# Mixing with four column frequencies per matmul, spectra kept by frequency, and x loaded by two queues

## The chip, the cores and the metric

The kernel runs on all 8 cores of one Trainium2 chip, with one image of the batch on each core and no exchange between them. The metric is the device time in microseconds (us) of the slowest core. Of the kernel before, three runs gave a median of 342.95 us (341.99 to 343.47).

## The reference

Two layers, each with a group normalization, a spectral convolution and a residual. Cut to what is computed:

```python
x = x + L0(gn(x))          # x: 8 images, 32 channels, 512 x 512, float32
x = x + L1(gn(x))
# gn: 16 groups of 2 channels, mean and variance over channels and pixels
# L0: the lowest 32 x 32 frequencies (rows ky 0..31, columns kx 0..31)
Wc  = einsum('or,rijc->oijc', proj, coeff_real + 1j*coeff_imag)
out = einsum('bcij,oijc->boij', rfftn(x)[:, :, :32, :32], Wc)
y   = irfftn(zero-padded out)
# L1: 12 column frequencies; rows 0..11 with w1, the last 12 rows with w2
lo = einsum('bixy,ioxy->boxy', x_ft[:, :, :12, :12],  w1)
hi = einsum('bixy,ioxy->boxy', x_ft[:, :, -12:, :12], w2)
```

The kernel mixes channels of x with the coefficients first and applies `proj` after it. The statistics of the second normalization come from the energy of the spectra, not from another pass over pixels.

## The kernel before, in words

One core has 32 channels of 1 MB each. Its program is written out by hand for each engine. Order within an engine is the order of the code, engines wait for each other by semaphores, and loops are unrolled. It has four stages.

1. **First pass.** SyncE loads the channels (`load_x`), 21 of them ahead. TensorE takes the row transform of a pair (`row_transform`), ScalarE copies it, TensorE turns it and takes the column transform (`turn_rows`, `col_transform`), and `take` forms the spectra, which ScalarE copies into `spec`, channel by channel with the 32 kx inside. VectorE and ScalarE sum squares.
2. **Mixing.** The 32 ky are eight blocks of four. Weights of a block are 1 MB of coefficients (real, then imaginary), loaded by `load_w0`: partitions 0 to 63 on SyncE's queue, 64 to 127 on ScalarE's, in groups; those of blocks 0 to 4 before mixing and of 5 to 7 behind `s_mix`. VectorE transposes them in 32 x 32 squares (`turn_w0`), ScalarE scales x's spectra of that block into `xbd` (`scale_x`), and TensorE mixes (`mix`). Between the blocks, `own_spectra` and `own_input1` select x's share of layer 1's input from `spec`, `added_spectra` and `added_input1` add the share of layer 0's output, and energies are summed.
3. **Layer 1.** `inverse_input0` prepares the inverse row transform, `layer1` multiplies 144 frequencies, and `inverse_input1` turns the result.
4. **Output.** For each of 32 channels TensorE takes both inverse transforms, VectorE adds them to x in place and ScalarE's queue stores. 18 channels stayed on the chip; the other 14 are loaded again by SyncE, three after mixing blocks 5, 6 and 7, two after layer 1, and nine behind stores.

The old mixing of a block is two passes (real and imaginary weights) over 32 kx; each matmul has 32 stationary columns and goes to the 32 PSUM partitions of column group kx % 4:

```python
for kx in range(K0):
    j, at = kx % 4, 64 * (kx // 4) + 8 * b
    last = nc.tensor.matmul(ymix[b][32 * j:32 * j + 32, at:at + 8],
                            tile[:, w_at + C * kx:w_at + C * kx + C],
                            view(xbd, 512 * (b % 2) + 16 * kx + 1 - f, [[4, 4], [1, 2]]), ...)
```

Of the kernel before, what the change touches and what calls it, by code (L numbers as in the profile page):

```python
# [15 lines left out]
K0 = 32  # L16
K1 = 12
# [15 lines left out]
    "mean": 1, "share": 1, "block": 4, "block_neg": 4, "first_half": 1, "not_first": 1, "swap": C, "quarter": 32,  # L33
    "pick": 2 * K0, "pick0": 2 * K0, "arr": 4 * 2 * K1, "arr0": 4 * 2 * K1, "pair_sum": P,
# [20 lines left out]
def constants():  # L55
# [19 lines left out]
    for q in range(4):  # L75
        for b in range(NB):
# [15 lines left out]
            for ri in range(2):  # L92
                col = 8 * b + 2 * q + ri
                put("pick", row_of(q, RE + ri, b), col, 1)
                put("pick0", row_of(q, RE + ri, b), col, np.sqrt(0.5) if col == 0 else 1)
    for i in range(2):
        put("center", z(i, COS, 0), row_of(0, RE, 0), -0.5)
        put("mean", z(i, COS, 0), 0, 1 / GROUP)
    for m in range(K1):
        q, b = m % 4, m // 4  # L100
        values = [(row_of(q, RE, b), 1), (row_of(q, IM, b), 1), (row_of(q, NEG_IM, b), 1), (row_of(q, RE, b), 1)]
        high = [row_of(n // 8, HIGH, n % 8) for n in (2 * m, 2 * m + 1)]
        values += [(high[0], 1), (high[1], 1), (high[1], -1), (high[0], 1)]
        for n, (row, v) in enumerate(values):
            col = 2 * K1 * (n // 2) + 2 * m + n % 2
            put("arr", row, col, v)
            put("arr0", row, col, 0.5 * v)
    t[:, AT["share"]] = 1 / GROUP
    t[:, AT["block"]:AT["block"] + 4] = part[:, None] // 32 == np.arange(4)
    t[:, AT["block_neg"]:AT["block_neg"] + 4] = -t[:, AT["block"]:AT["block"] + 4]  # L110
    t[:, AT["first_half"]] = np.where(part < 32, 0.5, 1)
# [4 lines left out]
    t[:, AT["quarter"]:AT["quarter"] + 32] = np.where(np.arange(32) < 2, 0, 0.5)  # L116
# [72 lines left out]
def two_layers(nc, x, coeff_re, coeff_im, proj, w1_re, w1_im, w2_re, w2_im, table, col_inv, out):  # L189
# [4 lines left out]
    with ctx:  # L194
# [39 lines left out]
        ymq = sb("ymq", 32)  # L234
# [7 lines left out]
        proj_neg = sb("proj_neg", P)  # L242
# [16 lines left out]
        ymix = [pa[:, 0:512]] * 4 + [m1[:, :]] * 2 + [pa[:, 512:1024]] * 2  # L259
# [54 lines left out]
        s_xbd = sem("s_xbd")  # L314
        s_tr = sem("s_tr")
# [7 lines left out]
        s_ymq = sem("s_ymq")  # L323
        s_ymd = sem("s_ymd")
        s_sx = sem("s_sx")
        s_ea = sem("s_ea")
        s_yl = sem("s_yl")
        s_tot = sem("s_tot")
# [19 lines left out]
        def loaded(c, half=1):  # L348
            if c == C - 1:
                return s_last[half], 16  # L350
            return s_x[c % NS], 16 * (c // NS + 1)

# [29 lines left out]
        def _(sp):  # L382
            def load_x(c):
                if c >= NS:
                    before = (c - NS) // 2 + 1
                    sp.wait_ge(s_fa, before)
                    sp.wait_ge(s_sqa, 2 * before)
                    sp.wait_ge(s_sqd, 2 * before)
                if c < C - 1:
                    sp.dma_start(xbuf(c % NS), xv[c]).then_inc(s_x[c % NS], 16)  # L390
                else:
                    for n in range(2):
                        part = slice(1024 * n, 1024 * n + 1024)
                        sp.dma_start(xbuf(c % NS)[:, part], xv[c][:, part]).then_inc(s_last[n], 16)
# [41 lines left out]
        def _(pe):  # L436
# [78 lines left out]
            def moments():  # L515
                pe.wait_ge(s_projs, 9)
# [5 lines left out]
            def own_spectra():  # L522
                pe.wait_ge(s_spec, 3)
                for kx in range(K0):
                    j = kx % 4
                    last = nc.tensor.matmul(sx[32 * j:32 * j + 32, 64 * (kx // 4):64 * (kx // 4) + 64],
                                            view(spec, kx, [[K0, C]]), con("pick" if kx else "pick0"),
                                            start=(kx < 4), stop=False, skip_group_check=True)
                last.then_inc(s_xsel, 1)

            def own_input1():
                for kx in range(K1):
                    for arr in range(4):
                        last = nc.tensor.matmul(lin[32 * arr:32 * arr + 32, 24 * kx:24 * kx + 24],
                                                view(spec, kx, [[K0, C]]),
                                                con("arr" if kx else "arr0", 24 * arr, 24),
                                                start=(kx == 0), stop=False, skip_group_check=True)
                last.then_inc(s_lx, 1)
# [7 lines left out]
            def mix(b):  # L546
                pe.wait_ge(s_xbd, 4 * (b + 1))
                for f in range(2):
                    pe.wait_ge(s_tr, 2 * b + f + 1)
                    tile, w_at = w0_part(b, f)  # L550
                    for kx in range(K0):
                        j, at = kx % 4, 64 * (kx // 4) + 8 * b
                        last = nc.tensor.matmul(ymix[b][32 * j:32 * j + 32, at:at + 8],  # L553
                                                tile[:, w_at + C * kx:w_at + C * kx + C],
                                                view(xbd, 512 * (b % 2) + 16 * kx + 1 - f, [[4, 4], [1, 2]]),
                                                start=(b in (0, 4, 6) and f == 0 and kx < 4), stop=(f == 1), skip_group_check=True)
# [21 lines left out]

            def added_input1():
                pe.wait_ge(s_ymq, 1)  # L580

                def rows_of(arr, col, dims):
                    return view(lin, col, dims, 32, 32 * arr)

                def lhs(t, j):
                    return t[:, 32 * j:32 * j + 32]

                def add(dst, left, right):
                    return nc.tensor.matmul(dst, left, right, start=False, stop=False, skip_group_check=True)

                for j in range(4):
                    k0 = 1 if j == 0 else 0
                    n, col, at = 3 - k0, 2 * K1 * (4 * k0 + j), 64 * k0
                    add(rows_of(0, col, [[96, n], [1, 24]]), lhs(proj_bd, j),
                        view(ym, at, [[64, n], [1, 24]]))
                    add(rows_of(1, col, [[96, n], [2, K1]]), lhs(proj_neg, j),
                        view(ym, at + 1, [[64, n], [2, K1]]))
                    add(rows_of(1, col + 1, [[96, n], [2, K1]]), lhs(proj_bd, j),
                        view(ym, at, [[64, n], [2, K1]]))
                pos, neg, cen = (t[0:32, 0:32] for t in (proj_bd, proj_neg, proj_c))  # L600
                add(rows_of(0, 0, [[1, 24]]), pos, ymq[0:32, 0:24])
                add(rows_of(1, 0, [[2, K1]]), neg, view(ymq, 1, [[2, K1]], 32))
                add(rows_of(1, 1, [[2, K1]]), pos, view(ymq, 0, [[2, K1]], 32))
# [436 lines left out]
```

## Time and profile before

| | us |
|---|---|
| median of three runs | 342.95 |
| the profiled execution, own time | 343.03 |
| its span (slowest core, core 6) | 341.2 |
| spans of the 8 cores | 334.1 to 341.2 |
| TensorE matmul busy | 241.2 (71%) |
| VectorE busy | 168.5 (49%) |
| ScalarE busy | 99.2 (29%) |
| moved by DMA | 94.64 MB, mean 277 GB/s |

### The profile page before, as it was taken

The page shows a single profiled execution, that of the slowest core. Times are in us where ns is not written, and L with a number is a line of the kernel's source. Part 1 is how long each engine was busy: PE and PEld are TensorE (multiplying, and loading weights), DVE is VectorE, ACT ScalarE, POOL GpSimd, SP SyncE. Part 2 cuts the span into 40 slices and gives each one's busy share as a digit, 9 for nine tenths or more (in the row PEclk, how much of TensorE's full clock was granted, in tenths as well). Part 3 has the DMA queues.
Part 4 walks back from the last instruction along what each step waited for, and adds up shares of the span by engine and source line. Part 5 has one row for each costly group of instructions (what it writes and reads, how often), then busy time and mean ns, then how long its engine had stood idle before and what let it go on. Part 6 is the DMA issues. An engine that isn't in the chain of part 4 may idle for free.

```text
span 341.2 us, 6116 instructions; the slowest of 8 cores (334.1 to 341.2 us)
## 1 busy us (share of the span) xinstructions
PE 241.2 (71%) x2564; PEld 135.1 (40%) x2564; DVE 168.5 (49%) x260; ACT 99.2 (29%) x201; POOL 3.5 (1%) x12
## 2 busy tenths in 40 slices
PE   0569799889998923553624889999999599994000
PEld 0114334335334523553524745545555254552000
DVE  0222442533536207783000018999999589997000
ACT  1235845645745111713500111121121112110000
POOL 1000000000000000000000000000000000000000
PEclk9979989999999975555555559999999979999555
DMA  6999999999999998645794357999999999999993
GB/s 167 323 333 339 345 337 334 334 339 342 329 350 246 204 194 174 134 131 123 187 275 133 123 164 260 304 313 332 327 337 313 316 391 339 348 355 350 348 362 138
DMA packets 15323, 94.64 MB, mean 277 GB/s; under 512 B 2240, under 2 KB 2368, under 8 KB 5568
## 3 DMA queue, kind: packets, MB, share of 16 engines
q1 hardware_dynamic: 8896, 55.33, 52.9%
q10 hardware_dynamic: 6400, 38.93, 34.9%
q8 instruction: 20, 0.33, 0.5%
q14 instruction: 7, 0.06, 0.1%
HBM read 60.70 MB, written 33.55 MB: 276 GB/s over the span
## 4 chain that ended last, share of the span: by engine, by line
DMA 23%; PE 22%; issue 20%; DVE 14%; SPq 9%; ACT 3%; ACTq 1%; DVEq 0%
DMA xres<-in_x_dram 20%; DVE xres L983 11%; SPq L390 8%; PE pa L439 4%; PE pa L553 3%; DMA xres<-n_L_conv_coeff_imag_dram 3%; PE pb L655 2%; ACT xbd L727 1%; PE m L633 1%; DVE gs L975 1%; PE pb L613 1%; PE m L553 1%; PE m L669 1%; ACTq L801 1%; DVE w L983 1%
## 5 line engine op out<-in xcount | busy, mean ns | idle before, releaser
L439 PE MATMUL pa<-xres,const 128*64 128x512 f32 x256 | 69.0, 651 | 22.3 <-DMA xres<-in_x_dram 22.1
L884 DVE SCALAR_TENSOR_TENSOR junk_d<-xres 128x1024 bf16<-128x1024 f32 x34 | 41.6, 1225 | 73.1 <-DMA xres<-in_x_dram 72.5
L727 ACT ACTIVATE gs<-pb 128x512 fp32r<-128x512 f32 x32 | 19.5, 608 | 89.5 <-PE m L670 28.0
L655 PE MATMUL pb<-spec,zall 112*32 112x512 f32 x256 | 37.9, 668 | 0.7 <-issue 0.7
L439 PEld LDWEIGHTS pa<-xres,const 128*64 128x64 f32 x256 | 18.6, 145 | 49.7 <-issue 49.3
L736 ACT ACTIVATE junk_a<-xres 128x1024 bf16<-128x1024 f32 x30 | 31.6, 1055 | 7.1 <-DMA xres<-in_x_dram 6.6
L983 DVE TENSOR_TENSOR xres<-t,xres 128x512 f32<-128x512 f32 x40 | 25.7, 684 | 1.8 <-PE t L670 1.5
L975 DVE TENSOR_TENSOR gs<-pb,gs 64x512 fp32r<-64x512 f32 x32 | 22.2, 695 | 8.2 <-ACT gs L727 7.3
L983 DVE TENSOR_TENSOR xres<-m,xres 128x512 f32<-128x512 f32 x40 | 25.7, 684 | 0.3
L983 DVE TENSOR_TENSOR xres<-pa,xres 128x512 f32<-128x512 f32 x40 | 25.7, 684 | 0.3
L936 DVE STREAM_TRANSPOSE xres<-xres 128x1024 f32<-128x1024 f32 x12 | 14.2, 1220 | 17.4 <-DMA xres<-n_L_conv_coeff_real_dram 16.1
L727 ACT ACTIVATE xbd<-turn,sv 32x96 f32<-32x96 f32 x32 | 14.7, 460 | 27.2 <-DVE turn L929 12.0
L481 PEld LDWEIGHTS pb<-const,turn 128*128 128x128 f32 x128 | 15.5, 191 | 13.3 <-issue 10.5
L669 PE MATMUL pa<-ci_hi,gs 128*128 128x512 f32 x42 | 17.6, 419 | 4.2 <-DVE gs L975 3.6
L669 PE MATMUL m<-ci_hi,gs 128*128 128x512 f32 x42 | 18.1, 432 | 1.8 <-DVE gs L975 1.1
L669 PE MATMUL t<-ci_hi,gs 128*128 128x512 f32 x44 | 18.7, 426 | 0.6
L553 PE MATMUL pa<-xbd,xres 128*32 128x8 f32 x640 | 10.5, 202 | 12.2 <-issue 9.4
L481 PE MATMUL pb<-const,turn 128*128 128x64 f32 x128 | 17.7, 281 | 1.4 <-ACT turn L727 1.4
L727 ACT ACTIVATE turn<-pa 128x512 f32<-128x512 f32 x16 | 9.6, 597 | 29.3 <-PE pa L439 29.3
L670 PE MATMUL t<-ci_lo,gs 128*128 128x512 f32 x44 | 17.4, 396 | 0.0
L670 PE MATMUL m<-ci_lo,gs 128*128 128x512 f32 x42 | 16.9, 403 | 0.0
L670 PE MATMUL pa<-ci_lo,gs 128*128 128x512 f32 x42 | 16.7, 397 | 0.0
(111 smaller groups left out, 209.0 us busy)
## 6 DMA issues: line engine op xcount, KB each, us to landing
xres<-in_x_dram SPq DMA_DIRECT2D x43, 1024.0 KB, 32.9
out_dram<-xres ACTq DMA_DIRECT2D x28, 1024.0 KB, 30.2
w<-in_x_dram SPq DMA_DIRECT2D x2, 1024.0 KB, 7.6
out_dram<-xres ACTq DMA_DIRECT2D x4, 512.0 KB, 4.7
out_dram<-w ACTq DMA_DIRECT2D x2, 1024.0 KB, 30.5
xres<-in_x_dram SPq DMA_DIRECT2D x2, 512.0 KB, 33.9
xres<-n_L_conv_coeff_real_dram SPq DMA_DIRECT2D x8, 128.0 KB, 3.5
xres<-n_L_conv_coeff_imag_dram SPq DMA_DIRECT2D x8, 128.0 KB, 4.9
```

What stands on the lines that cost most here:

```text
L390: sp.dma_start(xbuf(c % NS), xv[c]).then_inc(s_x[c % NS], 16)
L439: return nc.tensor.matmul(fa[s % 2][64 * i:64 * i + 64, :], con("row_dft", 64 * j, 64), xres[:, at:at + W], start=(j == 0), stop=(j == NJ ...
L481: last = nc.tensor.matmul(zb[:, 0:2 * K0], cols[:, P * w:P * w + P], con("col_dft", 64 * w, 64), start=(w == 0), stop=(w == NW - 1))
L553: last = nc.tensor.matmul(ymix[b][32 * j:32 * j + 32, at:at + 8], tile[:, w_at + C * kx:w_at + C * kx + C], view(xbd, 512 * (b % 2) + 16 * ...
L655: last = nc.tensor.matmul(g_rows[q % 2][32 * t:32 * t + 32, :], lhs, row_inv[0:INV_K, H * (t % 2):H * (t % 2) + H], start=True, stop=True)
L669: nc.tensor.matmul(yb[u % NY], lhs, ci_hi[:, :], start=True, stop=False)
L670: nc.tensor.matmul(yb[u % NY], lhs, ci_lo[:, :], start=False, stop=True).then_inc(s_y, 1)
L727: return nc.scalar.activation(dst, src, ACT.Copy, scale=scale)
L736: nc.scalar.activation(junk_a[:, :].bitcast(BF16), xres[:, at:at + 1024], ACT.Square, accum_out=sq[:, NP * n + s:NP * n + s + 1]).then_inc ...
L884: nc.vector.scalar_tensor_tensor(junk_d[:, :].bitcast(BF16), xs, 1.0, xs, ALU.mult, ALU.mult, accum_out=sq[:, col:col + 1]).then_inc(s_sqd, 1)
L975: nc.vector.tensor_tensor(low, g_rows[q % 2][64:128, :], low.bitcast(FP32), ALU.subtract)\
L983: nc.vector.tensor_tensor(xs, yb[u % NY], xs, ALU.add).then_inc(s_add, 1)
```

## The change

- **Mixing.** One matmul takes the weights of four kx at once, 128 stationary columns, against the x spectra of the same four kx, 32 moving columns. Only the four diagonal 32 x 8 blocks of the 128 x 32 product are wanted; `own_products` picks them. A block has 16 matmuls where it had 64.
- **Spectra.** `spec` is kept frequency by frequency with the channels inside, so `own_spectra` is 8 matmuls of 128 columns and a small one (it was 32), and VectorE's transpose of it reads contiguously.
- **Layer 1's input.** `own_input1` is one matmul that selects rows by a table (it was 48). `added_input1` is three matmuls behind a new `early_input0` and a ScalarE copy (it was 25 matmuls). VectorE then transposes the result (`input1`).
- **Scaling and copies.** `scale_x` is shared: two copies on ScalarE and two on GpSimd. The products leave PSUM in copies of 32 partitions, after each pair of blocks, the last pair partly on VectorE.
- **Queues.** Odd channels and the large table are loaded by ScalarE's queue, even ones by SyncE's. ScalarE's half of the weights of blocks 0 to 4 is issued inside the first pass.

```diff
 def load_x(c):                                   # SyncE: even channels; ScalarE: odd ones
...
-            load_x(0)
-            load_x(1)
-            sp.dma_start(const[:, SOON:NCONST], table[:, SOON:NCONST]).then_inc(s_const, 16)
-            sp.dma_start(proj_in[0:C, :], proj).then_inc(s_proj, 16)
-            for c in range(2, C):
+            for c in range(0, C, 2):
                 load_x(c)
...
             def own_spectra():
                 pe.wait_ge(s_spec, 3)
-                for kx in range(K0):
-                    j = kx % 4
-                    last = nc.tensor.matmul(sx[32 * j:32 * j + 32, 64 * (kx // 4):64 * (kx // 4) + 64],
-                                            view(spec, kx, [[K0, C]]), con("pick" if kx else "pick0"),
+                for k in range(8):
+                    nc.tensor.matmul(sx[:, 64 * k:64 * k + 64], spec[:, P * k:P * k + P], con("pick"),
...
             def own_input1():
-                for kx in range(K1):
-                    for arr in range(4):
...
+                nc.tensor.matmul(lin[:, 0:K1 * C], con("own1"), spec[:, 0:K1 * C], start=True, stop=False,
+                                 skip_group_check=True).then_inc(s_lx, 1)
...
             def mix(b):
-                pe.wait_ge(s_xbd, 4 * (b + 1))
+                pe.wait_ge(s_xbd, 2 * (b + 1))
+                pe.wait_ge(s_xbdp, 2 * (b + 1))
                 for f in range(2):
                     pe.wait_ge(s_tr, 2 * b + f + 1)
                     tile, w_at = w0_part(b, f)
-                    for kx in range(K0):
-                        j, at = kx % 4, 64 * (kx // 4) + 8 * b
-                        last = nc.tensor.matmul(ymix[b][32 * j:32 * j + 32, at:at + 8],
-                                                tile[:, w_at + C * kx:w_at + C * kx + C],
-                                                view(xbd, 512 * (b % 2) + 16 * kx + 1 - f, [[4, 4], [1, 2]]),
...
+                    for k in range(8):
+                        at = 256 * (b % 2) + 32 * k
+                        last = nc.tensor.matmul(ymix[b // 2][:, at:at + 32], tile[:, w_at + P * k:w_at + P * k + P],
+                                                view(xbd, 512 * (b % 2) + 64 * k + 1 - f, [[16, 4], [4, 4], [1, 2]]),
...
+            def early_input0():
+                pe.wait_ge(s_ym, 10)
+                for k in range(3):
+                    last = nc.tensor.matmul(pb[0:32, P * k:P * k + P], ym[:, 64 * k:64 * k + 32], proj_bd[:, :],
...
             def added_input1():
-                pe.wait_ge(s_ymq, 1)
...
+                pe.wait_ge(s_low1, 1)
+                nc.tensor.matmul(lin[:, 0:K1 * C], con("add1", 0, P, 32), csb[0:32, 0:K1 * C], start=False, stop=False,
...
             own_spectra()
+            own_input1()
             mix(0)
             own_energy()
             mix(1)
-            own_input1()
             mix(2)
             mix(3)
+            early_input0()
             mix(4)
-            pe.wait_ge(s_ym, 2)
             added_spectra(0, 4)
+            added_input1()
             mix(5)
-            pe.wait_ge(s_ym, 4)
+            pe.wait_ge(s_ym, 15)
             added_spectra(4, 6)
-            added_input1()
             mix(6)
...
+            def products(n, quads):
+                act.wait_ge(s_mix, 2 * n + 2)
+                for j in quads:
+                    for k0, k1 in ((0, 1), (1, 8)) if j == 0 else ((0, 8),):
+                        copy(*own_products(n, j, k0, k1), scale=(0.5 if k1 == 1 else 1.0)).then_inc(s_ym, 1)
...
             for s in range(NP - 1):
+                if 2 <= s < 8:
+                    load_x(NS + 2 * (s - 2))
+                if s == 9:
+                    used = (RING0 + NR - 1) // 2 + 1
+                    act.wait_ge(s_fa, used)
...
+                if 9 <= s:
+                    load_w0(act, (s - 9) // 2, (s - 9) % 2, (2, 3))
                 squares(s)
```

TensorE's order from the first to the last matmul of blocks 0 to 4 (`spec` are x's spectra, `xbd` the scaled ones, `pa` and `m` the sums in PSUM). Before:

```order
L526 MATMUL m<-const,spec 32x64 x32
L553 MATMUL pa<-xbd,xres 32x8 x64
L543 MATMUL t<-se,const 128x1
L553 MATMUL pa<-xbd,xres 32x8 x64
L534 MATMUL t<-const,spec 32x24 x48
L553 MATMUL pa<-xbd,xres 32x8 x64
L553 MATMUL pa<-xbd,w 32x8 x64
L553 MATMUL m<-xbd,w 32x8 x64
```

The same place now:

```order
L537 MATMUL m<-const,spec 128x64 x8
L539 MATMUL m<-const,spec 32x1
L543 MATMUL t<-spec,const 128x384
L560 MATMUL pa<-xbd,xres 128x32 x16
L549 MATMUL t<-se,const 128x1
L560 MATMUL pa<-xbd,xres 128x32 x32
L560 MATMUL pa<-xbd,w 128x32 x16
L590 MATMUL pb<-proj_bd,ym 32x128 x3
L560 MATMUL m<-xbd,w 128x32 x16
```

`own_input1` (L534 before, L543 now) moved ahead of the mixing, and `early_input0` (L590) stands ahead of the fifth block.

ScalarE's order, with the DMAs that it issues, around the weights of blocks 0 to 4 at the end of the first pass. Before:

```order
L727 ACTIVATE turn<-pa 128x512
L371 DMA xres<-in_L_conv_coeff_real_dram 32x1024 x2
L727 ACTIVATE spec<-m 128x448
L727 ACTIVATE turn<-pb 128x512
L371 DMA xres<-in_L_conv_coeff_imag_dram 32x1024 x2
L727 ACTIVATE zall<-pb 128x2x32
L371 DMA xres<-in_L_conv_coeff_real_dram 32x2x1024 x2
L727 ACTIVATE spec<-m 128x64
```

Now, at the tenth and the eleventh of the 16 channel pairs:

```order
L392 DMA xres<-in_L_conv_coeff_real_dram 32x1024 x2
L728 ACTIVATE junk_a,sq<-xres 128x1024 x2
L719 ACTIVATE turn<-pb 128x512
L719 ACTIVATE turn<-pa 128x512
L719 ACTIVATE zall<-pb 128x2x32
L719 ACTIVATE spec<-m 128x16x32
L392 DMA xres<-in_L_conv_coeff_imag_dram 32x1024 x2
```

The twelve DMAs that stood behind the last pair's row transform are spread over pairs ten to fifteen, two per pair.

## Rows read from the trace of the kernel before

**Rows 1.** The page, busy share of the DMA engines in 40 slices, tenths.

```profile
DMA  6999999999999998645794357999999999999993
```

**Rows 2.** Stretches: length, busy PE, PEld, DVE, ACT, POOL (records), PEclk, DMA, GB/s.

```profile
117.00:137.00 20.00, 7.76 (x101) 6.97 (x100) 7.15 (x11) 3.96 (x9) 0.55 (x1) 0.66 0.95 183
137.00:191.00 54.00, 28.36 (x1211) 25.42 (x1214) 16.22 (x18) 17.75 (x44) 1.31 (x4) 0.50 0.62 174
198.00:205.00 7.00, 6.30 (x37) 2.89 (x32) 1.56 (x3) 1.69 (x3) 0.00 (x0) 0.50 0.73 215
205.00:314.00 109.00, 100.23 (x496) 54.12 (x494) 101.14 (x159) 18.35 (x31) 0.00 (x0) 0.98 0.98 329
```

**Rows 3.** The chain that ended last: start, length, what.

```profile
119.89 9.91 DMA xres<-n_L_conv_coeff_imag_dram
129.83 1.25 DVE xres L936
...
133.07 1.93 DVE turn L929
```

**Rows 4.** Timeline, 82 to 123 us: start, length, queue or engine, what.

```profile
82.56 5.19 SPq L371 DMA_DIRECT2D xres<-n_L_conv_coeff_real_dram  x2
...
117.29 0.86 ACTq L371 DMA_DIRECT2D xres<-n_L_conv_coeff_real_dram  x2
...
122.91 0.22 ACT L727 ACTIVATE spec<-m 128x64 f32<-128x64 f32 x1 [1.37 <-PE m L511]
```

**Rows 5.** Timeline, the first block of mixing.

```profile
137.06 1.90 PE L553 MATMUL pa<-xbd,xres 128*32 128x8 f32 x128 [2.84 <-ACT xbd L727]
```

**Rows 6.** Waits of TensorE: us in total, times, longest.

```profile
PE pa L553 <- issue: 10.8, 5, 4.7
...
PE m L553 <- issue: 4.4, 1, 4.4
PE t L534 <- issue: 3.9, 1, 3.9
...
PE m L633 <- issue: 2.4, 2, 1.9
PE t L589 <- issue: 2.4, 1, 2.4
```

**Rows 7.** The page, queue of instructions: packets, MB, share.

```profile
q8 instruction: 20, 0.33, 0.5%
```

**Rows 8.** Line L481's loads (ns min/median/max, first and last start); timeline: loads, matmuls.

```profile
L481 PEld LDWEIGHTS pb<-const,turn x128: 186/192/192, 27.3 to 121.0; 128*128 128x128 f32 x128
...
108.48 0.97 PEld L481 LDWEIGHTS pb<-const,turn 128*128 128x128 f32 x8 [0.81 <-issue]
...
162.11 0.50 PEld L565 LDWEIGHTS m<-ymd,proj_bd 128*128 128x128 f32 x2
...
188.81 1.97 PE L613 MATMUL pb<-proj_bd,ym 128*64 128x128 f32 x8
```

**Rows 9.** Stretches of TensorE's clock, columns as in rows 2.

```profile
120.00:123.40 3.40, 2.38 (x18) 2.16 (x18) 0.00 (x0) 0.57 (x3) 0.00 (x0) 1.00 1.05 205
...
188.27:191.69 3.42, 3.42 (x73) 3.05 (x74) 0.74 (x2) 0.98 (x2) 0.56 (x1) 0.50 0.66 273
201.93:205.34 3.41, 3.41 (x14) 1.08 (x7) 0.69 (x1) 1.19 (x2) 0.00 (x0) 0.50 1.01 406
```

**Rows 10.** Timeline: ScalarE's scaling and copy of products, GpSimd's small product.

```profile
135.09 3.87 ACT L727 ACTIVATE xbd<-turn,sv 32x96 f32<-32x96 f32 x8 [11.96 <-DVE turn L929]
...
158.98 0.29 POOL L1008 TENSOR_SCALAR ymd<-ym,const 128x2 f32<-128x2 f32 x1
...
168.25 0.26 ACT L727 ACTIVATE ym<-m 128x112 f32<-128x112 f32 x1
```

**Rows 11.** Timeline: TensorE around the start of layer 1.

```profile
187.25 1.12 PE L613 MATMUL pb<-proj_bd,ym 128*64 128x128 f32 x4
...
190.71 1.79 PE L633 MATMUL m<-prod,w 128*32 128x4 f32 x98
```

More of the change, by code:

```diff
@@ L98, in constants, with spec_row, to @@
         put("mean", z(i, COS, 0), 0, 1 / GROUP)
+    def spec_row(m, ri):
+        return row_of(m % 4, RE + ri, m // 4)
+    def to(arr, m, v):
+        return 32 * arr + 2 * m + v
     for m in range(K1):
[L100 to L107, printed above, removed]
+        for v in range(2):
+            put("own1", spec_row(m, v), to(0, m, v), 1)
+            put("add1", 2 * m + v, to(0, m, v), 1)
+        put("own1", row_of(m % 4, NEG_IM, m // 4), to(1, m, 0), 1)
+        put("add1", 2 * m + 1, to(1, m, 0), -1)
+        put("own1", spec_row(m, 0), to(1, m, 1), 1)
+        put("add1", 2 * m, to(1, m, 1), 1)
+        re, im = (row_of(n // 8, HIGH, n % 8) for n in (2 * m, 2 * m + 1))
+        for row, arr, v, sign in ((re, 2, 0, 1), (im, 2, 1, 1), (im, 3, 0, -1), (re, 3, 1, 1)):
+            put("own1", row, to(arr, m, v), sign)
+        k = K1 - m
+        for row, arr, v, sign in ((2 * k, 2, 0, 1), (2 * k + 1, 2, 1, -1), (2 * k + 1, 3, 0, 1), (2 * k, 3, 1, 1)):
+            put("add1_first", row, to(arr, m, v), sign)
+    put("add1_first", 1, to(0, 0, 1), -1)
+    put("add1_first", 1, to(1, 0, 0), 1)
+    for arr in range(2):
+        put("add1_swap", 0, to(arr, 0, arr), -1)
     t[:, AT["share"]] = 1 / GROUP
     t[:, AT["block"]:AT["block"] + 4] = part[:, None] // 32 == np.arange(4)
-    t[:, AT["block_neg"]:AT["block_neg"] + 4] = -t[:, AT["block"]:AT["block"] + 4]
-    t[:, AT["first_half"]] = np.where(part < 32, 0.5, 1)
     t[:, AT["not_first"]] = part >= 32
@@ L388, in load_x @@
                     sp.wait_ge(s_sqd, 2 * before)
[L389 to L394, printed above, removed]
+                sp.dma_start(xbuf(c % NS), xv[c]).then_inc(s_x[c % NS], 16)
             def load_again(q):
@@ L801, in store, with load_x @@
                     act.dma_start(ov[ORDER[q]][:, part], xbuf(slot)[:, part]).then_inc(s_out[slot], 16)
-            for s in range(NP - 1):
+            def load_x(c):
+                if c >= NS:
+                    before = (c - NS) // 2 + 1
+                    act.wait_ge(s_fa, before)
+                    act.wait_ge(s_sqa, 2 * before)
+                    act.wait_ge(s_sqd, 2 * before)
+                if c < C - 1:
+                    act.dma_start(xbuf(c % NS), xv[c]).then_inc(s_x[c % NS], 16)
+                else:
+                    for n in range(2):
+                        part = slice(1024 * n, 1024 * n + 1024)
+                        act.dma_start(xbuf(c % NS)[:, part], xv[c][:, part]).then_inc(s_last[n], 16)
+            load_x(1)
+            act.dma_start(const[:, SOON:NCONST], table[:, SOON:NCONST]).then_inc(s_const, 16)
+            act.dma_start(proj_in[0:C, :], proj).then_inc(s_proj, 16)
+            for c in range(3, NS, 2):
+                load_x(c)
+            for s in range(NP - 1):
+                if 2 <= s < 8:
[3 more added lines that the diff above has]
+                    act.wait_ge(s_fa, used)
+                    act.wait_ge(s_sqa, 2 * used)
+                    act.wait_ge(s_sqd, 2 * used)
+                if 9 <= s:
+                    load_w0(act, (s - 9) // 2, (s - 9) % 2, (2, 3))
                 squares(s)
@@ L837, in _ @@
             energy(0, 0, NB).then_inc(s_ex, 1)
-            for b in range(NB - 2):
+            for b in range(NB - 1):
                 act.wait_ge(s_mix, b + 1)
-                scale_x(b + 2)
+                if b + 2 < NB:
+                    scale_x(b + 2)
                 if b < NB - len(RING):
@@ L928, in spectra_by_channel @@
                 dve.wait_ge(s_zb, NP)
[L929 removed]
+                nc.vector.transpose(xt[:, :], spec[:, :]).then_inc(s_xt, 1)
             def turn_w0(b):
@@ L956, in _ @@
                         .then_inc(s_cil, 1)
+                if b == 5:
+                    input1()
+            dve.wait_ge(s_mix, NB)
+            for j in range(1, 4):
+                nc.vector.tensor_copy(*own_products(3, j, 0, 8)).then_inc(s_ym, 1)
             dve.wait_ge(s_tot, 1)
@@ L998, in _, with scale_x @@
             nc.gpsimd.memset(prod[:, :], 0.0).then_inc(s_zero, 1)
+            def scale_x(b):
+                for q in range(2, 4):
+                    part = slice(32 * q, 32 * q + 32)
+                    nc.gpsimd.tensor_scalar(view(xbd, 512 * (b % 2) + 4 * q, [[16, K0], [1, 3]], 32, 32 * q),
+                                            xt_of(q, b), sv[part, 7:8], None, ALU.mult).then_inc(s_xbdp, 1)
             pool.wait_ge(s_rs, 2)
```

159 lines of the change are left out of this document (69 added, 90 removed).

## The prediction

> **What bounds the kernel now.** I read the DMA share of the page first. It is full from the second slice to about 137 us and again from about 212 us, with a hole between [rows 1]. The stretches give the hole its size: 183 GB/s from 117 to 137 us, 174 in mixing, 215 up to 205 us, then 329 [rows 2]. The output stage is a matter of bytes: its DMA share is 0.98 up to 314 us, where VectorE's additions are over, and the span goes on for 27 us of stores [rows 2]. So what makes it start earlier or later should move the end one for one, as the same channels are loaded again at the same steps of the mixing. The question is when layer 1 ends.
>
> The chain shows what sets the start of mixing: the imaginary weights of block 0 land at 129.80 us, are transposed in 1.25, and only behind that transpose does VectorE's order come to the means and the variance, then 1.93 of turning x's spectra and ScalarE's scaling [rows 3]. The spectra themselves were ready at 123.13 us [rows 4]. The late half of the weights is ScalarE's: SyncE issued its own from 82.56 us, ScalarE only from 117.29 us, behind its copies [rows 4].
>
> In mixing, TensorE is busy for 28.4 of 54 us [rows 2]. A block takes it 1.90 us for 128 records, 15 ns each [rows 5]. The waits say where the rest is: "issue" for 10.8 + 4.4 us in front of matmuls of the mixing, 3.9 in own_input1 and 2.4 in added_input1, together 21.5, and 2.4 in layer 1 [rows 6]. The instruction queue moves 20 packets of 16 KB [rows 7] for 2564 records, one per 128, and the stalls come about as often once mixing has begun. I take them for the loading of code that is used up in 1.9 us.
>
> **The change part by part.** The sum runs on the clock of the profiled execution: 343.03 us of its own, a span of 341.2 and 1.8 around it, and 0.1 above the median of 342.95.
>
> *First pass.* Bytes and DMA engines stay; both queues have 16 channels. I take nothing for it. The bounds: 1 us sooner, since ScalarE's queue starts without waiting for SyncE's issues, to 3 us later, if ScalarE stands at its issues (SyncE spent 5.19 us on two weight DMAs against a full queue [rows 4]); with 99.2 us of work in the span it should catch up.
>
> *Start of mixing.* Weights of block 0 are now next behind the last channels on both queues. One MB at 183 to 215 GB/s [rows 2] is some 5 us after the last channel, 113 us, so about 119; turned by 121.5, before the last spectra leave PSUM at 122.91 [rows 4]. From the end of that transpose to the turn of the spectra it was 2.0 us [rows 3], of which the means, 0.4, now lie beside the last take: 122.9 + 1.6 = 124.5. The turn of the spectra reads contiguously, so I take the 1.25 of a weight transpose [rows 3] for the 1.93: 125.8. Two copies on ScalarE at 0.48 [rows 10] give 126.8. GpSimd's two I put between 0.3, its tiny product [rows 10], and 1 us each; at 0.5 they hide there and later behind a block. On TensorE 18 records of own_spectra and 2 of own_input1 stand in between, see below: mixing starts at 128.6 with the low clock and 126.8 with the high one, against 137.06 [rows 5]. Gain 8.5 us.
>
> *The price of a load of 128 columns.* The matmul of 32 columns ran four abreast in the four column groups, hence the 15 ns. The new one fills all groups and has none abreast. Eight loads of 128 float32 columns take 0.97 us at 2.4 GHz, of which the last alone is 0.19: (0.97 - 0.19)/7 is 0.11 a record. At 1.2 GHz the two loads of L565 take 0.50 in all, and eight matmuls that stream 128 columns 1.97, so at most 0.25 a record with the end of the last in it [rows 8]. I take twice 0.11, 0.22. A block of 32 records is then 7.0 us at 1.2 GHz, or 3.7 at 2.4, where it was 1.90. The quarter as many instructions do not help here: the columns loaded are the same, and the parallelism over column groups is lost.
>
> The Trainium skill, TensorE: Matmul & The Clock Gate, Part 3 on packing small matmuls, says the same against this change: small outputs should go to separate column groups, where they run at once. By it the block would cost four times 1.90, 7.6 us. The rows 5 and 8 agree with it.
>
> *The clock.* Mixing ran at 0.50 throughout [rows 2]. Ahead of it, the last stretch at 1.00 has 18 loads of 128 columns with few moving ones, and the fall came at its end, though TensorE was busy for most of it. At 0.50 the clock stayed low through records of narrow operands that were busy without a break from 188.27 us on, while the 512-column matmuls from 201.93 us were followed by the rise (0.50 in that stretch, 0.98 behind it [rows 2]) [rows 9]. The new mixing is made of just such loads with 32 moving columns. So I take 1.2 GHz.
>
> *TensorE from the first block to layer 1,* at 1.2 GHz: 8 blocks with 256 records at 0.22, 56.3 us. Between them: own_energy 0.4; the fifth block now waits for early_input0, and that for ScalarE's two scalings (2 x 0.48) and five product copies (0.27 each, the 0.26 of a 112-column copy [rows 10]), 2.4, plus its own six records 1.3; added_spectra(0, 4) 1.8; added_input1 2.2 (two records of 384 columns at 3 x 0.22, four of 0.22); the wait for the products of blocks 4 and 5, again behind two scalings, 2.4; added_spectra(4, 6) 0.5; totals 0.4; the last products, shared with VectorE, 0.9, and added_spectra 0.5. From there to layer 1 as before, 190.71 - 187.25 = 3.5 [rows 11]. Together 16.3. The issue waits of 21.5 go: 32 records now last 7 us, far longer than a packet took to come. So 128.6 + 56.3 + 16.3 = 201.2 for the start of layer 1, against 190.71 [rows 11]: 10.5 later. Queued behind TensorE's two new waits are the mixing itself, and behind that ScalarE's weight DMAs and SyncE's three channels. They have room: the weights of a block need 5 to 6 us, a block 7.
>
> *Layer 1.* It is unchanged, and its code can be loaded ahead while TensorE is slow: 2.4 off [rows 6]. VectorE's transpose of the input (1.25) hides beside block 6.
>
> Sum: +10.5 - 2.4 = +8.1 for the start of the output stage and the end. 343.0 + 8.1 = 351.1; I say 351. Plainly: 8.5 us gained in front and 21.5 + 2.4 of stalls gone, against 56.3 - 8 x 1.9 = 41.1 of loads added; the rest between the blocks costs nearly the same.
>
> **The rivals.**
>
> *The high clock holds in mixing (faster).* With 128-column loads back to back TensorE hardly stands still, and the first pass shows 2.4 GHz for work with pauses. Against it stand rows 9. Priced at 0.115 a record: start 126.8, blocks 29.4, between them 11.0 (the two waits stay 2.4, products 0.9, the rest halves): layer 1 starts at 167 in place of 190.7, less 2.4: 26 earlier, 317 us. Weights do not forbid it: 8.4 MB at 200 GB/s behind 113 us are there at 155. The sign turns once three of the eight blocks run at 2.4 GHz (8.1 over the 3.3 that each gives back). By the Trainium skill, TensorE: Matmul & The Clock Gate, Part 1, sustained activity releases the throttle and only idle gaps bring it back, which gives this case if a weight load counts as activity; in rows 9, continuous records of narrow operands did not.
>
> *The high clock for a part of it.* The matmuls of 224 and 384 moving columns behind block 4 might lift it for some blocks; each block at 2.4 GHz gives 3.3 us back. Two to five of them: 334 to 344.
>
> *The weights of block 0 come no sooner.* Two queues share the same DMA engines; if ScalarE's issues stall or its queue falls behind, the means again wait for a transpose near 130 us and the 8.5 us are lost: 351 + 8.5 = 359.6.
>
> *The stalls were not code.* If each of the waits named issue were a fixed cost between groups of matmuls, some 10 us of them would stay. They come every 128 records inside a block, in the middle of a line, which speaks against it: 358 to 362. I count it with the one before.
>
> **How the numbers follow.** The forecast, low clock and early start: 0.74. Its own range is 345 to 357: at 0.213 a record 2 us less, ScalarE's waits half as long 2 less, and upwards 0.24 a record 5 more. High clock: 0.15, 312 to 324. A part: 0.05. No early start or stalls that stay: 0.06, up to 360. The range 338 to 360 holds most of the first, half of the third and the fourth, 0.8 in all. Within 0.5% (1.7 us, about what a measurement here can tell from no change) ends at 344.7: 0.03 of the forecast and 0.02 of the partial case. Faster is the high clock and 0.03 of the partial one, 0.18; slower is the rest, 0.77.
>
> **What would show it.** In the changed profile a block's 32 records should last 7.0 us with PEclk at 0.50, and PEld should be busy nearly throughout; 3.7 us and 1.00 would be the first rival. The first block should start at about 128.6 us, its weights turned before the means; a start near 137 is the third rival. Waits of TensorE named issue should be below 2 us from mixing to layer 1; ScalarE's products should be what it waits for, twice 2.4 us. The output stage should look the same, 8 us later. The forecast is wrong above all if the clock rises, for the high one would take back 27 of the 56 us.

## The result and the profile after

The changed kernel takes 358.08 us (median of 9 runs, 355.32 to 359.71), the kernel before on the same chip 342.86 us (10 runs, 340.74 to 345.23): a ratio of 1.044, 95% interval 1.040 to 1.048. It is slower by 15.2 us. The forecast was 351, in a range of 338 to 360. Ratios and their intervals leave out executions in which one die ran at a lower granted clock, such as the highest ones of 334.5, 329.01 and 327.37 us below. The profiled execution took 357.47 us of its own with a span of 355.4, against 343.03 and 341.2: 14.2 us more in the span.

The page of the changed kernel, engines, granted clock and DMA share in 40 slices, and the queue of instructions:

```profile
PE 282.6 (79%) x1626; PEld 175.9 (49%) x1626; DVE 169.6 (48%) x265; ACT 94.9 (27%) x193; POOL 13.1 (4%) x27
...
PEclk9989989999999955555555557999999996999555
...
DMA  7999999999999934540963327999999999999994
...
q8 instruction: 13, 0.21, 0.3%
```

The first half reads as before. Then the hole in the DMA share [rows 1] is no shallower and one slice longer, and PEclk is 5 nearly all through it. TensorE is busy for 282.6 us where it was 241.2, with 938 records fewer. The stretches of the start, of mixing, layer 1 and output (length, busy PE, PEld, DVE, ACT, POOL, PEclk, DMA, GB/s):

```profile
117.00:129.00 12.00, 10.73 (x59) 8.67 (x58) 5.37 (x11) 4.18 (x9) 2.09 (x4) 0.86 0.88 256
129.00:197.50 68.50, 63.17 (x284) 60.46 (x282) 16.30 (x18) 11.63 (x34) 8.75 (x16) 0.50 0.45 119
202.60:210.20 7.60, 5.04 (x290) 4.76 (x289) 0.00 (x0) 0.29 (x1) 0.00 (x0) 0.50 0.02 4
217.80:328.80 111.00, 100.18 (x494) 54.24 (x493) 100.65 (x159) 18.17 (x30) 0.00 (x0) 0.97 0.99 321
```

Mixing is a stretch of weight loads: PEld is busy for 60.46 of 68.5 us. Its DMA share is 0.45 where it was 0.62 [rows 2]: the weights come with time to spare. The output stage is again full of bytes.

The timeline at the start of mixing, at layer 1 and at the start of the output:

```profile
115.89 1.25 DVE L947 STREAM_TRANSPOSE xres<-xres 128x1024 f32<-128x1024 f32 x1
117.65 1.25 DVE L947 STREAM_TRANSPOSE xres<-xres 128x1024 f32<-128x1024 f32 x1 [0.52 <-DMA xres<-n_L_conv_coeff_imag_dram]
123.35 0.23 DVE L923 COPY ym<-zall 128x128 f32<-128x128 f32 x1 [4.46 <-ACT zall L719]
...
125.86 1.25 DVE L940 STREAM_TRANSPOSE turn<-spec 128x1024 f32<-128x1024 f32 x1
...
129.73 6.87 PE L560 MATMUL pa<-xbd,xres 128*128 128x32 f32 x32
...
202.69 2.40 PE L625 MATMUL m<-prod,w 128*32 128x4 f32 x140
206.30 2.11 PE L625 MATMUL m<-prod,w 128*32 128x4 f32 x128 [1.21 <-issue]
209.76 0.51 PE L625 MATMUL m<-prod,w 128*32 128x4 f32 x20 [1.34 <-issue]
...
217.81 1.29 DVE L1006 TENSOR_TENSOR xres<-t,xres 128x512 f32<-128x512 f32 x2 [1.59 <-PE t L662]
```

The weights of block 0 are turned by 118.9 us, before the means (at 123.35), where they used to hold the means up [rows 3]. A block takes 6.87 us, against 1.90 [rows 5]. The first addition of the output, at 217.81, was here before:

```profile
205.64 1.29 DVE L983 TENSOR_TENSOR xres<-t,xres 128x512 f32<-128x512 f32 x2 [1.53 <-PE t L670]
```

TensorE's waits from mixing on, in the changed kernel (us in total, times, longest):

```profile
PE m L625 <- issue: 2.6, 2, 1.3
...
PE m L583 <- ACT ym L719: 2.3, 1, 2.3
PE pb L590 <- ACT ym L719: 2.3, 1, 2.3
PE m L583 <- DVE ym L979: 1.0, 1, 1.0
PE t L613 <- ACT junk_s L776: 0.8, 1, 0.8
```

No wait named issue of half a microsecond is left in mixing; those of layer 1 [rows 6] are as long as before.

So the path divides at three marks. The first block starts 7.3 us earlier (129.73 against 137.06 [rows 5]). From there to layer 1 it is 73.0 us instead of 53.6, 19.3 more. Layer 1, up to the first addition, takes 15.1 us instead of 14.9, and from that addition to the end of the span it is 137.6 instead of 135.6. -7.3 + 19.3 + 0.2 + 2.0 is 14.2. The medians of the eight cores say much the same: the first block 6.9 us earlier, the first addition 13.6 us later, and the stage behind it about 1 us longer (135.25 us against 134.10).

### The profile page after: what moved, and what is told of

It is laid out like the page before. It is cut to its first block and busy times, and to the rows that moved or that the text cites. A ratio compares the mean times of both kernels' runs of the same rounds, so it can differ in the third digit from the quotient of the medians.

```text
span 355.4 us, 4254 instructions; the slowest of 8 cores (351.4 to 355.4 us)
## 1 busy us (share of the span) xinstructions
PE 282.6 (79%) x1626; PEld 175.9 (49%) x1626; DVE 169.6 (48%) x265; ACT 94.9 (27%) x193; POOL 13.1 (4%) x27
## 5 line engine op out<-in xcount | busy, mean ns | idle before, releaser
L895 DVE SCALAR_TENSOR_TENSOR junk_d<-xres 128x1024 bf16<-128x1024 f32 x34 | 41.7, 1225 | 73.3 <-DMA xres<-in_x_dram 72.6
L560 PEld LDWEIGHTS pa<-xbd,xres 128*128 128x128 f32 x96 | 20.8, 333 | 0.6 <-issue 0.6
L560 PE MATMUL pa<-xbd,xres 128*128 128x32 f32 x96 | 20.7, 400 | 0.0
L661 PE MATMUL t<-ci_hi,gs 128*128 128x512 f32 x44 | 19.3, 440 | 0.6
L719 ACT ACTIVATE xbd<-turn,sv 32x96 f32<-32x96 f32 x16 | 7.4, 461 | 42.0 <-PE pa L560 21.1
L661 PEld LDWEIGHTS m<-ci_hi,gs 128*128 128x128 f32 x42 | 8.1, 193 | 19.0 <-DVE gs L998 17.6
```

What stands on the lines that cost most here:

```text
L560: last = nc.tensor.matmul(ymix[b // 2][:, at:at + 32], tile[:, w_at + P * k:w_at + P * k + P], view(xbd, 512 * (b % 2) + 64 * k + 1 - f, [ ...
L661: nc.tensor.matmul(yb[u % NY], lhs, ci_hi[:, :], start=True, stop=False)
L719: return nc.scalar.activation(dst, src, ACT.Copy, scale=scale)
L895: nc.vector.scalar_tensor_tensor(junk_d[:, :].bitcast(BF16), xs, 1.0, xs, ALU.mult, ALU.mult, accum_out=sq[:, col:col + 1]).then_inc(s_sqd, 1)
```

## Experiments

Kernels were run in three groups, each with the kernel before on its own chip: 338.14, 338.35 and 342.74 us. So ratios are compared, not times of different groups. The changed kernel itself ran on the chip of the result and, as the last experiment, on that of the third group.

**The price of the load: 32 columns in four groups again.** Everything else of the change stays.

```diff
-                    for k in range(8):
-                        at = 256 * (b % 2) + 32 * k
-                        last = nc.tensor.matmul(ymix[b // 2][:, at:at + 32], tile[:, w_at + P * k:w_at + P * k + P],
-                                                view(xbd, 512 * (b % 2) + 64 * k + 1 - f, [[16, 4], [4, 4], [1, 2]]),
+                    for kx in range(K0):
+                        k, j = kx // 4, kx % 4
+                        at = 256 * (b % 2) + 32 * k + 8 * j
+                        last = nc.tensor.matmul(ymix[b // 2][32 * j:32 * j + 32, at:at + 8],
+                                                tile[:, w_at + C * kx:w_at + C * kx + C],
+                                                view(xbd, 512 * (b % 2) + 16 * kx + 1 - f, [[4, 4], [1, 2]]),
```

> The changed kernel with the old mixing: 64 matmuls a block, 32 stationary columns each, one per column group; all else as changed. Theory A (the price of the change is the loads of 128 columns that no longer run four abreast, and the stalls named issue are code that runs out after 128 records): a block is 1.9 us of matmuls again, but the issue waits come back, so 4 to 5 us a block in place of 7.0; mixing starts at 129.7 us as in the changed kernel, layer 1 some 20 us earlier than there (202.7), time 335 to 342 us. Rival B (the reordering costs it: ScalarE's copies of products, early_input0 and the longer chain of the input of layer 1): those all stay, so the time stays at 355 to 360.

Measured: 327.52 us (327.26 to 327.62), ratio 0.970 (0.966 to 0.973). One edit turns 4.4% slower into 3.0% faster. Its timeline and its waits:

```profile
133.53 1.89 PE L561 MATMUL pa<-xbd,xres 128*32 128x8 f32 x127 [0.58 <-issue]
139.61 1.09 PE L561 MATMUL pa<-xbd,xres 128*32 128x8 f32 x68 [4.19 <-issue]
```

```profile
PE pa L561 <- issue: 7.0, 3, 4.2
...
PE pb L561 <- issue: 6.6, 2, 4.1
...
PE m L627 <- issue: 2.8, 2, 1.6
```

A block is back at 1.9 us of matmuls, and 13.6 us of issue waits come with it: 3.6 us a block in all, less than the 4 to 5 expected, so the time lies below the 335 to 342 us expected as well. The two waits of 2.3 us for ScalarE's copies of products are still there, so the new order is not what makes the changed kernel slower. The loads of 128 columns are what the change pays for.

**64 columns in two groups**, 32 matmuls per block, 16 moving columns:

```diff
+                    for k in range(8):
+                        for h in range(2):
+                            at = 256 * (b % 2) + 32 * k + 16 * h
+                            last = nc.tensor.matmul(ymix[b // 2][64 * h:64 * h + 64, at:at + 16],
+                                                    tile[:, w_at + P * k + 64 * h:w_at + P * k + 64 * h + 64],
```

> The changed kernel with 64 stationary columns a matmul, in two column groups: 32 matmuls a block. Theory A: 64 records at 0.055 us (128 columns loaded in two parts of the array at 1.2 GHz) is 3.5 us a block, and 128 records last 7 us, longer than the 3.4 us that a packet of code took in layer 1, so no issue wait in mixing: layer 1 at about 129.7 + 28 + 17 = 175 us, 28 earlier than in the changed kernel, time 329 to 333 us, below both kernels. Rival B: no change from 358. Rival C (the issue waits are a fixed cost per group of matmuls and not code): waits of half the size of before come back, 335 to 345.

Measured: 327.84 us (327.22 to 330.36), ratio 0.973 (0.967 to 0.979).

```profile
130.54 3.60 PE L561 MATMUL pa<-xbd,xres 128*64 128x16 f32 x64
134.59 7.01 PE L561 MATMUL pa<-xbd,xres 128*64 128x16 f32 x128
```

```profile
PE m L628 <- issue: 2.9, 2, 1.8
```

64 records last 3.60 us, 56 ns each: a quarter of the 0.22 us of a record of 128 columns, since half the columns are loaded and two loads run abreast. There is no issue wait in mixing, so the eight blocks take 8 x 3.60 = 28.8 us, as against 15.2 + 13.6 = 28.8 with 32 columns. The two shapes come out the same for different reasons.

**The clock: 128 moving columns per load.** The changed kernel with each moving operand four times as wide, the same 32 columns repeated; the mixing's sums are then not the reference's.

```diff
-                        last = nc.tensor.matmul(ymix[b // 2][:, at:at + 32], ...
-                                                view(xbd, ..., [[16, 4], [4, 4], [1, 2]]),
+                        last = nc.tensor.matmul(ymix[b // 2][:, min(at, 384):min(at, 384) + 128], ...
+                                                view(xbd, ..., [[0, 4], [16, 4], [4, 4], [1, 2]]),
```

> The changed kernel with 128 moving columns in place of 32 in each mixing matmul; the 96 others repeat and land on other sums, so the values of the mixing are not the reference's. Loads of 128 columns take 0.21 us at 1.2 GHz and so does streaming 128 columns, so at an unchanged clock the block stays at 7.0 us and the time at 357 to 360. If the low clock comes from the few moving columns, the granted clock goes to 1.00 in mixing, a block takes 3.7 us and the time falls by up to 26 us, to 332. If it comes from something else (power, gaps between blocks), it stays at 0.50.

Measured: 329.28 us (328.89 to 329.52), ratio 0.975 (0.972 to 0.979). Its timeline and four stretches:

```profile
130.29 5.22 PE L560 MATMUL pa<-xbd,xres 128*128 128x128 f32 x32
135.48 7.50 PE L560 MATMUL pa<-xbd,xres 128*128 128x128 f32 x64
```

```profile
129.00:134.00 5.00, 5.00 (x23) 4.39 (x24) 5.00 (x5) 1.62 (x4) 1.52 (x3) 0.57 0.02 9
134.00:146.00 12.00, 12.00 (x109) 12.00 (x108) 6.55 (x8) 4.55 (x12) 4.39 (x8) 1.00 0.72 190
...
150.00:155.00 5.00, 5.00 (x34) 5.00 (x32) 0.00 (x0) 0.00 (x0) 0.00 (x0) 0.66 0.00 0
155.00:162.00 7.00, 6.29 (x48) 5.40 (x46) 3.98 (x5) 1.59 (x4) 1.34 (x3) 1.00 0.71 169
```

The granted clock rises to 1.00 within the first block, and the next three last 3.75 to 3.79 us each. That is 0.12 us a record with 128 moving columns, close to the 0.11 that the prediction took for a load alone at the high clock, so four times the streamed work costs next to nothing. It does not stay up throughout: the fifth and the seventh block stand behind waits of 2.26 us for ScalarE and take 5.49 and 5.13 us, the fifth with the clock at 0.66 from 150 to 155 us. The number of loads and their columns are those of the changed kernel, and TensorE is busy without a break in the first block of both; yet the changed kernel stayed at 0.50 on all eight cores, while from 134 to 142 us this one has 1.00 on seven and 0.95 on the other. What differs is the streamed columns, so here it is they, not the weight loads, by which the clock came up. The high clock that the prediction gave as a rival exists once more columns are streamed: by the ratios, 1.044 and 0.975 of 343 us, it is 24 us below the changed kernel.

**The loading: x by one queue again,** with ScalarE's weights behind the last pair as before.

```diff
-            for c in range(0, C, 2):
+            load_x(0)
+            load_x(1)
...
+            for c in range(2, C):
                 load_x(c)
...
-                if 9 <= s:
-                    load_w0(act, (s - 9) // 2, (s - 9) % 2, (2, 3))
```

> The changed kernel with the loading of before: all of x on SyncE's queue and ScalarE's half of the weights of blocks 0 to 4 issued behind the last copies. Theory A: mixing starts at about 137 to 138 us in place of 129.7, all else the same: 365 to 367 us. Rival D (the two queues gave nothing, the early start comes from VectorE's shorter transpose and the reordered copies): 358 to 360.

Measured: 360.0 us (359.5 to 360.37), ratio 1.066 (1.062 to 1.070). Mixing starts at 132.8 to 136.3 us on the eight cores (127.8 to 131.2 in the changed kernel; 127.5 to 129.6 in the kernel with 32 columns, on the same chip), and TensorE again waits for the means:

```profile
PE t L539 <- DVE ym L915: 7.6, 1, 7.6
```

The time alone would fit the rival's 358 to 360, as the kernel before is faster on this chip than on that of the result; the start of mixing and the ratio speak against it.

**Only ScalarE's weights late,** x still by two queues:

```diff
-                if 9 <= s:
-                    load_w0(act, (s - 9) // 2, (s - 9) % 2, (2, 3))
...
             copy_rows(s)
+            load_w0(act, 0, 0, (2, 3))
...
```

> The changed kernel with x on two queues, but ScalarE's half of the weights of blocks 0 to 4 issued at the old place, behind the last copies. If the early start of mixing is due to the early issue of these weights, it goes back to 134 to 137 us and the time is 5 to 8 us above the changed kernel's, as e4. If it is due to the two queues for x, nothing changes.

Measured: 359.92 us (358.94 to 360.97), ratio 1.063 (1.060 to 1.067), mixing starts at 133.0 to 135.8 us (127.5 to 129.7 in the kernel with 64 columns in a new order, on the same chip). VectorE's timeline:

```profile
127.06 2.37 DVE L950 STREAM_TRANSPOSE xres<-xres 128x1024 f32<-128x1024 f32 x2 [10.69 <-DMA xres<-n_L_conv_coeff_real_dram]
129.36 0.18 DVE L926 COPY ym<-zall 128x128 f32<-128x128 f32 x1
```

The means stand behind the late weights, as before the change. The gain of the loading is in when ScalarE issues its weights; with x on one queue or on two, mixing starts 5 to 6 us later without that, and by the ratios the kernel is about 2% behind the changed one.

**The kernel before with only the new loading,** its mixing untouched:

```diff
-            for c in range(2, C):
+            for c in range(0, C, 2):
                 load_x(c)
...
             for s in range(NP - 1):
+                if 2 <= s < 8:
+                    load_x(NS + 2 * (s - 2))
...
+                if 9 <= s:
+                    load_w0(act, (s - 9) // 2, (s - 9) % 2, (2, 3))
```

> The kernel before with nothing but the loading of the changed one: odd channels on ScalarE's queue and its half of the weights of blocks 0 to 4 issued in the first pass. Theory A: mixing starts 6 to 8 us earlier, the issue waits stay at some 20 us: 6 to 8 us faster than before (e4, the reverse, was 6 us slower by its start of mixing). Rival: the code of the mixing comes at its own pace and starts no earlier, so the gain is lost in longer issue waits: 0 to 3 us.

Measured: 332.33 us (329.52 to 334.5), ratio 0.979 (0.973 to 0.985). Mixing starts at 126.8 to 129.3 us. Issue waits are what they were:

```profile
PE pa L544 <- issue: 8.6, 4, 3.4
...
PE m L544 <- issue: 4.8, 2, 3.9
...
PE t L580 <- issue: 4.1, 1, 4.1
...
PE t L525 <- issue: 3.3, 1, 3.3
```

That is 20.8 us, against 21.5 in the kernel before. By the ratios, then, the new loading alone gives 2.1 of the 3.0% that the change gives with 32 columns.

**64 columns, with ScalarE's copies waited for one block later.**

```diff
             mix(3)
-            early_input0()
             mix(4)
+            early_input0()
             added_spectra(0, 4)
-            added_input1()
             mix(5)
-            pe.wait_ge(s_ym, 15)
-            added_spectra(4, 6)
+            added_input1()
             mix(6)
-            totals(0)
+            pe.wait_ge(s_ym, 15)
+            added_spectra(4, 6)
             mix(7)
+            totals(0)
```

> The kernel of e2 (64 stationary columns) with TensorE's two waits for ScalarE's product copies put behind the next block: early_input0 after block 4, added_input1 after block 5, added_spectra(4, 6) after block 6, totals(0) after block 7, and the turn of layer 1's input after the last weights. If each of the two waits of 2.3 us is on the path, as the rows of e2 say (PE for ACT ym, 2.3 twice), and the wait of totals 0.8, the mixing is 4 to 5 us shorter than in e2 and so is the time. If ScalarE, which has 3.4 us of work a block, is what bounds blocks of 3.5 us, the waits only move in front of other blocks: 0 to 2 us.

Measured: 321.53 us (320.94 to 329.01), ratio 0.950 (0.947 to 0.953), where the same mixing in the old order had 0.973. Layer 1 starts at 168 to 170 us (174 to 177), and no wait of TensorE for ScalarE's copies of products is left. From the first block to layer 1 it is 40.3 us instead of 46.5. `totals(0)` and VectorE's turn of layer 1's input moved behind later blocks too, so the 6.2 us are not those two waits alone (4.6 us), but both were on the path.

**64 stationary columns with 64 moving ones**, one PSUM bank per block, and half of each product thrown away:

```diff
+ymix = [pa, pb, pa, pb]
...
+                            at = 512 * (b % 2) + 64 * k
+                            last = nc.tensor.matmul(ymix[b // 2][64 * h:64 * h + 64, at:at + 64], ...,
+                                                    view(xbd, ..., [[0, 2], [16, 4], [4, 4], [1, 2]]),
```

> The kernel of e2 with 64 moving columns in place of 16, each block on a PSUM bank of its own, so the values are the reference's. At 1.2 GHz both a load of 64 columns and the streaming of 64 take 0.107 us, so at an unchanged clock nothing changes (as e2). If more streamed columns raise the clock, as in e3, it is 1.00 for most of the mixing; a block's matmuls then take 1.9 us, but its 64 records need half a packet of code (1.7 us at 3.4 us a packet) and ScalarE 3.4 us, so the blocks gain little and the matmuls between them and the final ones up to 5 us: 0 to 8 us below e2.

Measured: 319.52 us (318.12 to 321.35), ratio 0.946 (0.942 to 0.950). A stretch of mixing:

```profile
135.00:145.00 10.00, 7.25 (x204) 6.80 (x202) 5.34 (x5) 5.70 (x17) 4.63 (x8) 0.96 0.98 253
```

PEclk is 0.96 (0.83 to 1.00 over the cores) where it was 0.50 with 16 moving columns, and layer 1 starts at 160 to 167 us.

**Both together,** the order of the one and the moving operand of the other, with one more wait ahead of the fifth block, which reuses the first one's PSUM:

```diff
             mix(3)
+            pe.wait_ge(s_ym, 5)
             mix(4)
+            early_input0()
```

> Both changes of e5 and e6 on the kernel of e2: waits put behind the next block, and 64 moving columns. If their gains are separate (6 and 8 us against before's ratio: 0.973 went to 0.950 and to 0.946), the ratio to before is 0.93, some 315 us beside a before of 338. If both only uncover the same floor (ScalarE's 3.4 us a block, the weights of blocks 5 to 7, or the output stage's bytes), it stays at 0.94 to 0.95, 318 to 321 us.

Measured: 317.77 us (317.19 to 327.37), ratio 0.928 (0.925 to 0.931), the fastest kernel here. A stretch and two waits:

```profile
145.00:155.00 10.00, 10.00 (x222) 8.85 (x222) 4.66 (x6) 4.15 (x12) 2.44 (x4) 1.00 1.05 265
```

```profile
PE m L628 <- issue: 5.2, 2, 3.5
...
PE m L628 <- DMA w<-in_L_conv_w_imag_dram: 3.2, 1, 3.2
```

Now layer 1 waits 3.2 us for its own weights: the start of layer 1 is no longer set by TensorE alone.

**The changed kernel once more,** unchanged, in the last group.

> The changed kernel as it is, beside the same runs of before, to have its ratio on the chip of the experiments: 1.044 by the first timing; e4 and e8 gave 1.066 and 1.063 there, so if they differ from it by the start of mixing alone it lies at 1.045.

Measured: 357.97 us (357.04 to 358.95), ratio 1.047 (1.042 to 1.051), and mixing starts at 127.0 to 130.3. The result stands, and the kernel with both edits, run beside it, is 40 us below it.

## Why the prediction was right in sign and short in size

*The price of a load.* Predicted 0.22 us a record and 7.0 us a block; measured 6.87 to 7.04. The eight add up to 55.7 us, for the predicted 56.3. The step held, and the experiments with 32 and 64 columns show that it is what the change pays for: without it the rest of the change is worth 3.0%. The Trainium skill, TensorE: Matmul & The Clock Gate, Part 3, says that small matmuls at different tile positions run at once in the array; both experiments agree, with 15 ns a record in four groups and 56 in two.

*The clock.* Predicted 1.2 GHz; PEclk 0.50 from 129 to 197.5 us. The rival of the high clock did not come, and the experiments with wider moving operands show on what that hung. The Trainium skill, TensorE: Matmul & The Clock Gate, Part 1, says that sustained activity releases the throttle. The trace does not bear this out for the changed mixing: PEld is busy for 60.46 of 68.5 us and PEclk stays at 0.50.

*The start of mixing.* Predicted 128.6 us, measured 129.73. The mechanism was as told: both orders of loading with late weights give about 2% of the time back. The term was 1.1 us too good, by the first pass, for which the prediction took nothing: the last spectra left PSUM at 124.97 us instead of 123.13 on the profiled cores, within its bound of 3 us later. The means, which wait for the same pair's last copy (4.46 us of VectorE), began at 123.35, and the turn of the spectra, at 124.5 in the sum, at 125.86. Why the first pass was longer was not tested.

*From the first block to layer 1.* Predicted 72.6 us with 16.3 between the blocks; measured 73.0. The two waits for ScalarE, predicted 2.4 each, were 2.3 each, and the issue waits of 21.5 went, as said.

*Layer 1: this step failed.* The prediction took 2.4 us off, as its code would be loaded ahead while TensorE was slow. Measured waits are 2.6 us, and from its start to the output 15.1 us instead of 14.9. The rows above show why: the matmuls of layer 1 stop after 140 records, then after 128, and a new lot starts 3.6 and 3.5 us after the one before it, though the 70 us ahead of it had used code at a crawl. From 202.6 to 210.2 us the core's DMA engines moved just two packets, both of 16 KB on the instruction queue, at 203.7 and 207.4 us, and the second and third lot start 2.6 and 2.3 us behind them; this is what ties the waits to code. In every variant the same two waits are there, 2.1 to 5.2 us. So at the start of layer 1 the engine had no more than 140 records of code ahead, and 128 records of 15 ns use a packet up faster than the next arrives. A slow stretch in front buys nothing. The Trainium skill, Runtime: NRT & Kernel Launch, Instruction fetch mechanics, names blocks of 256 instructions; 3252 records in 13 packets here, 250 in each, agree. The same section of the Trainium skill says that the fetch is hidden behind the issue of instructions; for these matmuls the trace shows otherwise, with 21.5 us of issue waits in the mixing of the kernel before.

*The output stage: a term left out.* Predicted to be the same; it lasted 2.0 us longer on the profiled core and 1 us longer by the medians of the cores. The profiled core has one long wait of VectorE for ScalarE in it, behind the issue of one store by ScalarE:

```profile
286.02 7.54 ACTq L792 DMA_DIRECT2D out_dram<-xres  x1
...
294.30 0.69 DVE L998 TENSOR_TENSOR gs<-pb,gs 64x512 fp32r<-64x512 f32 x1 [7.11 <-ACT gs L719]
```

The longest such wait before was 3.5 us, and the longest issue of a store was this one:

```profile
267.36 3.95 ACTq L801 DMA_DIRECT2D out_dram<-xres  x1
```

The longer wait is on every core, 4.8 to 7.1 us against 1.5 to 3.5. On the profiled core VectorE waits for 10.0 us in all in this stage, against 6.0, so its additions take 4.0 us longer, and the stores behind them make up for 2.0 of that. No experiment was made on it, so why that store was held longer stays open.

The sum: +8.1 was predicted and +14.2 measured. Start 1.1, between the blocks 0.4, layer 1 2.6 and output 2.0 make up the 6.1. The measured 358.08 us lies outside the 345 to 357 that the prediction gave the forecast alone. It is inside 338 to 360 only because that range was drawn wide enough for the rivals, which is luck. Two of the rivals (weights no sooner, stalls that stay) would have given nearly the measured time, but neither is what happened: the weights came early and the stalls in mixing went.

## What to carry to other kernels

Before fusing small matmuls, count the stationary columns loaded, not the instructions: 32-column matmuls in four column groups load four abreast, and a fused 128-column matmul gives that up. Where loads set the pace, widening the moving operand was free and brought the high clock; 64 columns in two groups with 64 moving ones was the best point here: 128 records last some 4.2 us at the high clock, and no issue wait above 0.6 us was left in mixing. Issuing a DMA some channel pairs earlier, so that no later step of an engine stands behind its data, was worth about 2% by itself; which queue carried x was worth nothing that these runs can tell beside it.

## What the runs showed of the hardware

- Float32 matmuls at 15 ns a record outrun the loading of code: the engine stops about every 128 records, and starts on the next lot 3.5 to 3.6 us after the last one in layer 1 of the changed kernel, where the DMA share is 0.02. In mixing with 32 columns it was 6.1 us from one lot to the next (133.53 to 139.61), at a DMA share of 0.98; there the instruction packet came at least 3.0 us after the lot had started, in layer 1 1.0. Whether the traffic of that stretch is what makes it slower was not tested.
- With loads of 128 columns every 0.22 us and 32 moving columns the granted clock was 0.50 for 68 us; with 128 moving columns it was 1.00 in the stretch from 134 us on, with the first block begun at 130.29. The two kernels differ in the moving operand alone (and where its products go). With 64 stationary and 64 moving columns it was 0.96 from 135 to 145 us.
- Halving the array's time in mixing (from 28.8 us at 64 columns to 15.2 at 32) gained nothing, as the code did not come faster.
